# A transformer block on one core: batch 0's chain and self attention placed among batch 1's cross tiles, and its experts around batch 1's chain

**Profile.** The page is one execution under the profiler, slowest core; times in us unless marked ns, Lnnn a source line. Parts: engine busy times, 40 slices in busy tenths (PEclk is TensorE's granted clock), DMA queues, the critical chain, the costliest instruction groups (busy, mean ns, idle before and its releaser), DMA issues.

```text
span 233.7 us, 6380 instructions
## 1 busy us (share of the span) xinstructions
PE 198.9 (85%) x2553; PEld 137.8 (59%) x2553; DVE 143.1 (61%) x262; ACT 150.8 (65%) x346; POOL 76.0 (33%) x110
## 2 busy tenths in 40 slices
PE   4799897989898989898886566687499999999995
PEld 1355263545454555454453243257298999999994
DVE  5392889989897979898224594759624631222111
ACT  4768664889887879898975363016825466656662
POOL 6127599897995119810101000204000400000000
PEclk9999999999999999999999965557859999999999
DMA  6934233363463322787037660000000000000000
GB/s 144 309 138 176 79 90 90 98 238 121 104 195 107 89 83 75 233 253 230 11 93 226 185 220 4 0 0 0 3 0 0 3 0 1 15 0 3 0 3 11
DMA packets 8686, 21.22 MB, mean 91 GB/s; under 512 B 1664, under 2 KB 2784, under 8 KB 8656
## 3 DMA queue, kind: packets, MB, share of 16 engines
q1 hardware_dynamic: 7344, 19.47, 27.2%
q0 software_dynamic: 592, 0.74, 1.3%
q10 hardware_dynamic: 720, 0.59, 0.7%
HBM read 17.52 MB, written 3.28 MB: 89 GB/s over the span
## 4 chain that ended last, share of the span: by engine, by line
PE 63%; DVE 18%; ACT 11%; issue 3%; DMA 2%; ACTq 1%; POOL 0%; DVEq 0%
PE ps L1415 12%; PE ps L1385 12%; PE ps L1162 11%; PE ps L1143 8%; DVE mx L565 6%; PE ps L1105 4%; ACT ex L941 4%; PE ps L1019 4%; DVE sm L670 2%; DMA wks<-in_wk 2%; ACT qst L930 2%; PE ps L1026 2%; PE ps L1038 1%; PE ps L1342 1%; DVE cT L668 1%
## 5 line engine op out<-in xcount | busy, mean ns | idle before, releaser
L565 DVE TENSOR_REDUCE mx<-ps 128x2 f32<-128x1024 f32 x64 | 75.5, 1222 | 13.2 <-PE ps L1105 13.2
L941 ACT ACTIVATE ex<-ps 128x512 f32<-128x512 f32 x128 | 70.2, 595 | 16.1 <-PE ps L1143 12.0
L980 ACT ACTIVATE cT<-ps,b1s 128x128 f32<-128x128 f32 x128 | 36.5, 369 | 26.1 <-PE ps L1385 26.1
L1162 PE MATMUL ps<-ex,vau 128*9 128x128 f32 x1024 | 40.3, 274 | 0.9 <-ACT ex L941 0.6
L1415 PE MATMUL ps<-kst,cT 128*128 128x128 f32 x256 | 35.5, 283 | 2.1 <-ACT cT L980 2.1
L1385 PE MATMUL ps<-xT,w1s 128*128 128x128 f32 x256 | 36.2, 287 | 0.0
L759 DVE SCALAR_TENSOR_TENSOR xs<-ps,wr,xs 128x128 f32<-128x128 f32 x32 | 11.2, 351 | 39.6 <-PE ps L1415 39.6
L1415 PEld LDWEIGHTS ps<-kst,cT 128*128 128x128 f32 x256 | 32.5, 199 | 2.5 <-ACT cT L980 2.5
L1385 PEld LDWEIGHTS ps<-xT,w1s 128*128 128x128 f32 x256 | 33.3, 203 | 0.3
L1143 PE MATMUL ps<-qst,kst 64*128 64x128 bf16 x512 | 25.5, 217 | 6.3 <-ACT ex L941 6.1
L1162 PEld LDWEIGHTS ps<-ex,vau 128*9 128x9 f32 x1024 | 21.7, 90 | 15.5 <-ACT ex L941 11.6
(11 more groups left out here) (204 smaller groups left out, 232.5 us busy)
## 6 DMA issues: line engine op xcount, KB each, us to landing
kst<-parts_d SPq DMA_DIRECT2D x84, 64.0 KB
w1s<-in_w SPq DMA_DIRECT2D x8, 512.0 KB, 4.4
kst<-in_w SPq DMA_DIRECT2D x8, 512.0 KB, 4.5
parts_d<-w1s SPq DMA_DIRECT2D x4, 768.0 KB, 4.1
cT<-in_ctxT SPq DMA_DIRECT2D x3, 512.0 KB, 5.7
cT<-in_ctxT SPq DMA_DIRECT2D x2, 256.0 KB, 4.8
picks<-in_pick ACTq DMA_DIRECT2D x1, 384.0 KB, 5.2
qkvs<-in_qkvw POOLq DMA_DIRECT2D x1, 192.0 KB, 3.5
```

What stands on the lines that cost most here:

```text
L565: dve.tensor_reduce(out=mx2[:, b, 2 * pair:2 * pair + 2, f], in_=ps[:, bank:bank + 2, :], axis=AX.X, op=ALU.max).then_inc(s["redA"], 1)
L941: act.activation(ex[:, e % NE, :], ps[:, EBANK["exp", e], :], ACT.Exp, scale=SCALE).then_inc(s["exp"], 1)
L980: act.activation(hid[j % AHEAD][:, n, :], ps[:, j % 2, 128 * n:128 * n + 128], ACT.Gelu, bias=b1s[:, FC * e + n:FC * e + n + 1]).then_inc( ...
L1162: last = pe.matmul(ps[32 * j:32 * j + DK + 1, 7, 128 * hg:128 * hg + 128], vau[:, NK * b + c, GH * hg + j, :], ex[:, (2 * t + j % 2) % NE, ...
```

**Timings so far.**

- median of three runs: 235.16 us (235.13 to 235.8)
- profiled execution, own time: 235.68 us
- its span: 233.7 us
- mean granted clock of PE: 0.934
- busy share PE, DVE, ACT, POOL: 85%, 61%, 65%, 33%
- chain that ended last: PE 63%, DVE 18%, ACT 11%, issue 3%

**Reference program.**

```python
x = x + xattn(layernorm(x), ctx, ctx)   # q, k, v projections; scores / sqrt(8); minus row maximum;
                                        # softmax; clip(attn, 1e-12); renormalise; @ v; out projection
x = x + attn(layernorm(x))              # qkv, rotary, alibi bias by distance, softmax, @ v, projection
h = layernorm(x)
logits = -dist2(h, keys) + h @ rw.T + rb
w = softmax(top4(logits))
x = x + sum_over_top4(w * (gelu(h @ w1[e].T + b1[e]) @ w2[e].T + b2[e]))
```

**Patch.** The jobs of batch 0's chain become entries of the maxima's ring (`RING_AT`), each in one of the two slots, issued by PE after a unit and taken by DVE in the ring's order. Batch 0's self attention goes into tiles 52 to 63 (`self_first`), on ring slots. The turn of the maxima is issued one tile earlier. After the tiles, batch 0's expert steps stand around batch 1's chain and self attention: GELUs 0 to 6 come before batch 1's exponentials, eight hidden buffers take the place of four, and the up products use banks 2-3, the down products banks 0-1. Copies of transposed weights and of v move from ACT to DVE. The POOL's order of the tables and of its maxima terms changes.

```diff
+        hid += [ex[:, i, :].rearrange("p (f t) -> p f t", f=FC) for i in range(4)]
-        AHEAD = 4
-        NORMS_AT = {34: "norms", 38: "kmxT", 44: "bound"}
+        N_HID = 8
+        N_EARLY = 7
+        SELF = [2, 3, 0, 1, 4, 5, 6, 7]
+        RING_AT = {32: "norms", 35: "kmxT", 38: "bound", 46: "sums", 50: "count", 51: "clip",
+                   52: "heads", 54: "proj", 56: "normed", 58: "qkv", 60: "qkT"}
 ...
+            return out + [("pair", 0), ("pair", 1)]
-                if t % 8 == 7 and t + 1 < TILES:
+                if t % 8 == 6 and t + 2 < TILES:
                     out.append(("turn", t // 8 + 1))
-        CHECK = TILES - 10
+        LEAST_AT, CLIP_AT = 37, 39
+        SELF_EXP_AT = {54: 0, 55: 1, 56: 2, 57: 3}
 # DVE
-            for u in range(N_UNITS):
-                maxima(u)
 ...
-            lowest(0)
-            check(0)
-            flagged(0)
-            clip_path(0)
-            normalise(0, 0, 0)
 ...
+            for job in JOBS:
+                kind, u = job
+                bank = 2 * SLOT[job]
+                if kind == "unit":
+                    maxima(u)
+                    if u == 47:
+                        lowest(0)
+                    if u == 49:
+                        check(0)
+                    if u == 55:
+                        normed(1, [0])
 ...
+                if kind == "sums":
+                    sums_in(0, bank)
+                if kind == "count":
+                    flagged(0, bank)
 ...
+                if kind == "qkT":
+                    qk_turned(0, bank)
 # DVE, after the tiles
+            logits_in(0)
+            rotate(1, 6)
+            qk_turned(1, 7)
+            ranks(0)
+            route(0)
             self_unit(4)
+            weighted(0)
             self_unit(5)
+            weighted(1)
 ...
 # ACT
                 exps(t, 0)
-                if t % 8 == 7 and t + 1 < TILES:
-                    rows(t // 8 + 1)
                 exps(t, 1)
+                if t % 8 == 6 and t + 2 < TILES:
+                    rows(t // 8 + 1)
+                if t in SELF_EXP_AT:
+                    self_exp(SELF_EXP_AT[t])
 ...
+            for j in range(N_EARLY):
+                gelu(j)
+            for u in range(NG, 2 * NG):
+                self_exp(u)
+            for j in range(N_EARLY, B * E):
+                gelu(j)
 # PE
+            def self_first(t):
+                if t == 52:
+                    slot_free(("pair", 0))
+                    scores2(0)
+                    scores2(1)
+                if t == 53:
+                    slot_free(("pair", 1))
+                    scores2(2)
+                    scores2(3)
+                if 56 <= t < 60:
+                    turn_weights(t - 56)
+                if 58 <= t < 62:
+                    attend(t - 58)
+                if t == 63:
+                    turn_sums2(0)
             for t in range(TILES):
                 scores(t)
 ...
+                if t + 8 + LEAD in RING_AT:
+                    ring_job(t + 8 + LEAD)
+                self_first(t)
                 if t:
                     values(t - 1)
-                first_batch(t)
 # PE, after the tiles
             turn_heads2(0)
+            sums_out(1, 4)
             project_out2(0)
+            count_good(1, 5)
             turn_normed2(0)
+            clip_path(1, [5, 6, 7, 4])
 ...
             up(0)
+            turn_heads(1, 5)
+            up(1)
+            project_out(1, ps[:, 5, 128:256])
+            logits(0)
+            up(2)
+            turn_normed(1, ps[:, 5, 256:384])
+            up(3)
+            project_qkv(1, 6)
+            up(4)
+            up(5)
+            turn_qk(1, 7)
+            lower(0)
+            for u in range(NG, 2 * NG):
+                scores2(u)
+            up(6)
+            lower(1)
+            up(7)
+            lower(2)
+            turn_weights(4)
+            lower(3)
+            turn_weights(5)
+            up(8)
+            attend(4)
+            lower(4)
 ...
```

More of the change, by code:

```diff
@@ L177, in build @@
         d_fg, d_fc, d_fs = ([sem(f"d_{n}{b}") for b in range(B)] for n in ("fg", "fc", "fs"))
-        f_C, f_Cc, f_sc, f_ex, f_max, f_pv, f_add, f_end, f_clr = ([sem(f"s_f_{n}{b}") for b in range(B)] for n in (
-            "C", "Cc", "sc", "ex", "max", "pv", "add", "end", "clr"))
+        f_C, f_Cc, f_sc, f_ex, f_max, f_pv, f_add, f_end, f_done, f_clr = ([sem(f"s_f_{n}{b}") for b in range(B)] for n in (
+            "C", "Cc", "sc", "ex", "max", "pv", "add", "end", "done", "clr"))
         s = {n: sem("s_" + n) for n in (
@@ L235, in build @@
         DJOBS = down_jobs()
-        DBANK = {job: 2 + i % 2 for i, job in enumerate(DJOBS)}
+        DBANK = {job: i % 2 for i, job in enumerate(DJOBS)}
         DBEFORE = {job: DJOBS[i - 2] for i, job in enumerate(DJOBS) if i >= 2}
-        LOGITS = [3, 6]
         V_BANK = [2, 3, 2, 3, 5, 6, 4, 5]
@@ L472, in _ @@
             rstds(1, 0, 1)
+            max_terms(6)
             bias_in(0)
-            rstds(2, 1, 2)
+            max_terms(7)
+            rstds(2, 0, 1)
+            rstds(3, 1, 2)
             bias_in(1)
-            rstds(3, 0, 1)
             route_exp(0)
@@ L579, in maxima, with normalise, sums_in @@
                     dve.tensor_tensor(m[:, :, 2], mxr[:], m[:, :, 1], ALU.subtract).then_inc(s["mpad"], 1)
-            def normalise(b, bank, before):
-                dve.wait_ge(s["oT"], before + b + 1)
+            def normalise(b, bank, again=False):
                 o = ps[:, bank, :].rearrange("p (n g c) -> p n g c", n=NG, g=GH)
                 r4 = rec[:, b, :].rearrange("p (n g) -> p n g", n=NG)
-                link(dve.reciprocal(r4, o[:, :, :, DK]))
-                dve.tensor_tensor(cn[:, b, :].rearrange("p (n g d) -> p n g d", n=NG, g=GH), o[:, :, :, 0:DK],
-                                  r4.unsqueeze(3).broadcast_to([128, NG, GH, DK]), ALU.mult).then_inc(s["cn"], 1)
+                first = dve.reciprocal(r4, o[:, :, :, DK])
+                if again:
+                    first.then_inc(f_done[b], 1)
+                    dve.wait_ge(f_done[b], 1)
+                else:
+                    link(first)
+                return dve.tensor_tensor(cn[:, b, :].rearrange("p (n g d) -> p n g d", n=NG, g=GH), o[:, :, :, 0:DK],
+                                         r4.unsqueeze(3).broadcast_to([128, NG, GH, DK]), ALU.mult)
+            def sums_in(b, bank):
+                dve.wait_ge(s["oT"], 2 * b + 1)
+                link(dve.tensor_copy(sumq[:, b, :].rearrange("p (n g) -> p n g", n=NG),
+                                     ps[:, bank, :].rearrange("p (n g c) -> p n g c", n=NG, g=GH)[:, :, :, DK]))
+                normalise(b, bank).then_inc(s["cn"], 1)
             def lowest(b):
@@ L626, in clip_path @@
                                 q = slice(32 * j, 32 * j + DK + 1)
-                                last = dve.tensor_tensor(facc[q, :], facc[q, :], ps[q, 4 * b + 2, 0:128], ALU.add)
+                                last = dve.tensor_tensor(facc[q, :], facc[q, :], ps[q, banks[1], 0:128], ALU.add)
                             last.then_inc(f_add[b], 1)
@@ L698, in _ @@
             k_parts(3)
-            for u in range(N_UNITS):
-                maxima(u)
[L701 to L707, removed]
-            lowest(0)
-            check(0)
-            flagged(0)
-            clip_path(0)
-            normalise(0, 0, 0)
[L714 to L720, removed]
+            for job in JOBS:
[9 more added lines that the diff above has]
+                        normed(1, [0])
+                if kind == "norms":
+                    norms_max(bank)
+                if kind == "kmxT":
+                    norms_over_all(bank)
+                if kind == "bound":
+                    bound_terms(bank)
+                if kind == "sums":
+                    sums_in(0, bank)
+                if kind == "count":
+                    flagged(0, bank)
+                if kind == "clip":
+                    clip_path(0, [bank, bank + 1, bank, bank])
+                if kind == "heads":
+                    heads_turned(0, bank)
+                if kind == "proj":
+                    dve.wait_ge(s["tab"], 1)
+                    project_in(0, 0, ps[:, bank, 0:128])
+                if kind == "normed":
+                    normed_turned(1, [0], ps[:, bank, 0:128])
+                if kind == "qkv":
+                    rotate(0, bank)
+                if kind == "qkT":
+                    qk_turned(0, bank)
             x2 = qsq[:].rearrange("p (b d) -> p b d", b=B)
@@ L768, in weighted @@
                     dve.wait_ge(s["b2a"], b + 1)
-            self_unit(0)
-            self_unit(1)
+            for u in range(NG):
+                self_unit(u)
+            lowest(1)
+            for u in range(NG):
+                weights_back(u)
+            sums2(0)
+            normalise2(0)
             dve.wait_ge(s["pv"], TILES)
             dve.tensor_copy(oS[:, 1, :], ps[:, 7, :]).then_inc(s["oS"], 1)
```

(238 more changed lines are left out.)

186 lines of the change are left out of this document (66 added, 120 removed).

**Forecast.** It took nearly full PE, DVE and ACT to bound the cross tiles, and a latency chain at half clock the stretch behind. Saving 19 us behind and paying 4.5 us in the tiles gave near 220, stated as 219.5 us, range 212 to 227.

**Outcome.** Change in run time: -6.8%.

| | before | after |
|---|---|---|
| median | 235.14 us (234.58 to 237.92, 6 runs) | 223.65 us (219.32 to 225.82, 6 runs) |
| profiled execution, own time | 235.68 us | 222.80 us |
| its span | 233.7 us | 220.9 us |
| mean granted clock | 0.934 | 0.976 |

The ratio is 0.9322, 95% interval 0.9253 to 0.9391.

What follows compares the result with a forecast made beforehand.

Steps and rivals of the forecast that it cites:

- 83 us behind the cross tiles, 19 less than before: After the cross tiles: experts, other products, first input, waits and output sum to 83 us, against about 102 before.
- The 57 us of experts: Behind the cross tiles: 64 groups of eight matmuls at 0.89 us each need 57 us.
- The first expert's input: Behind the cross tiles: 4 us until the first expert has its input.
- Batch 1's other products: Behind the cross tiles: about 12 us, estimated from their durations in the timeline.
- The output: At the kernel's end: 3 us of output.
- 7 us for waits and low clock: Behind the cross tiles: 7 us while ACT changes between GELU and 16 exponentials of 0.39 us.
- The jobs of batch 0's chain, 6 us: Cross tiles: 5.5 us of small DVE operations, and eight jobs taking ring slots; 6 us for both after the slack.
- 0.5 us for the last twelve tiles: Last twelve tiles: 16 exponentials more on ACT, 12 x 1.19 + 5 = 19.5 us, against about 19 before.
- 2 us from the turns: Cross tiles: turning the maxima a tile earlier returns 2 us.
- Net 4.5 us in the cross stretch: Cross tiles: jobs, last twelve tiles and earlier turns together cost 4 to 5 us more.
- the clock as the whole story: After the tiles: most of the 11 to 16 us gain is clock; holding it returns 9 us or more; no chance given.
- The path to a slower kernel: Jobs stall ring and tiles 1.5 us each, half clock through sixteen experts adds 28 us: near 245 us; slower 0.05.

**Why the prediction was right.**

The main cause, shown: batch 0's experts run while batch 1's chain waits, and batch 0's chain and self attention no longer stand behind the cross tiles. From the last cross values to the end the kernel before takes 102.6 us, the changed one 84.6. With the experts put back behind batch 1's chain and all else as changed, it takes 92.9 us and the kernel 230.77 us. So the cover is worth 8.3 us there (10.7 us by the ratios of the times) and the work moved away 9.7. The cover costs nothing in the tiles, which take the same time with it and without it to 0.2 us. The moved work costs 7.4 us in the tiles (the last values start 98.9 us after tile 0 with it and with the turns of the maxima where they were, 91.5 us in the kernel before), so it brings about 2.3 us net. The earlier turns bring 2.6 us. The 7.4 and the 2.6 rest on one run. At full clock, held by fillers (unused products of the identity matrix) in both kernels, the stretch behind the tiles takes 97.3 us before and 80.0 us after: 17.3 us of difference with no low clock in either.

The prediction was 219.5 us, range 212 to 227; the median is 223.65 us and the ratio corresponds to 0.9322 x 235.14 = 219.2 us. Its own terms, 19 us off and 4.5 us on, give 220.7 us and not 219.5; the 1.2 us have no reason. By its steps:

- **83 us behind the cross tiles, 19 less than before.** Measured 84.6 and 18.0. The 57 us of experts hold. The first expert's input took 5.7 us (136.3 to 142.0) where 4 were allowed, a serial path of copy, projection, variances, POOL's power of 0.57 us, normalisation and transpose. Batch 1's other products come to about 12 us, as allowed, if the experts count as 57: with the fillers PE is busy for 70.6 us behind the first expert's start, of which about 1.8 are fillers. The output takes 2.4 us, where 3 were allowed.
- **7 us for waits and low clock.** The terms above leave 7.5 us for it. The clock was 0.50 for 3.4 us from 142 us and for 6.8 us from 159 us. With 23 fillers in the two waits ahead of them it stayed at full speed, and 80.0 us were needed in place of 84.6: 4.6 us are the clock's in the profiled execution. The wait near 155 us was put down to ACT's changes between GELU and exponentials; it is also DVE's, as PE idles 1.68 us there for a weighted add.
- **The jobs of batch 0's chain, 6 us, in small operations and in DVE waiting for the next unit of maxima.** (The jobs share the two PSUM slots through which those units reach DVE.) Tiles 36 to 52 took 4.9 us more with the earlier turns, and tile 52 came 5.5 us later than in the kernel before with the turns put back. The size held, but the second half of the reasoning did not: DVE's waits for units were 2.8 us in 84 to 114 us after, while DVE was idle 3.5 us in 84 to 112 us before. What grew are the small operations between the reductions, from 0.8 us (20 reductions, 28 us) to 4.1 us (19 reductions, 30 us). That a slot taken by a job was filled again while DVE worked on the job would explain the waits; no run tests it.
- **0.5 us for the last twelve tiles.** The term was too small: 1.9 us (21.6 us against 19.7). The floor of 19.5 us (its own terms give 19.3) counted ACT alone. In the same tiles PE carries batch 0's self-attention scores, 1.06 us for two units, and ACT waits 0.87 and 0.86 us right behind the two pairs; it is busy 9.86 of 10 us only from 120 us on.
- **2 us from the turns.** Tile 24 came 1.9 us earlier; with the turns put back alone the last values came 2.6 us later.
- **Net 4.5 us in the cross stretch.** Measured 4.8 us from tile 0, 5.2 with a later start. That this sum came out so near is partly luck: the last twelve tiles cost 1.4 us more than allowed, and the jobs and turns together about 1.1 us less.

A rival reading, the clock as the whole story, falls. In the kernel before, 57 fillers held the clock at 1.00 and brought 2.9 us at the median and 5.3 us behind the tiles. The clock costs both kernels about the same there (5.3 and 4.6 us), though it was low for 30.7 us before and for 10.2 us after: before, much of it fell on a chain in which PE also waited (busy 7.45 of 10 us at 140 to 150 us), after, most of it on experts that kept PE fully busy (6.00 of 6 us at 160 to 166 us).

The path to a slower kernel (jobs of 1.5 us each, the clock at half speed through sixteen experts) did not open: a job cost 5.5 / 8 = 0.7 us, and from 166 to 210 us PE was busy without a break at a clock of 1.00.

The Trainium skill (TensorE: Matmul & The Clock Gate, What's actually happening) says that the clock is gated to half rate by default and that activity releases it. The fillers agree: unused products alone took the mean clock of the kernel before from 0.934 to 1.00.

**What to carry to other kernels.**

A serial chain of small operations behind a throughput stage is paid twice, in idle engines and in what waits behind it. Putting the next stage's independent work over the chain was the larger gain here (8.3 us, at no cost in the tiles). Hiding a chain under the stage before helps less when that stage is full: 9.7 us won behind it, 7.4 us paid in it. Count the hiding price as the small operations' own time on the fullest engine, and sum every engine's load in the tiles that receive the work. Before crediting a gain to the clock, hold the clock up with unused products in the waits and see what is left. A microsecond of low clock cost more here where PE was fully busy than where it also waited for others.

**What the runs showed of the hardware.**

- A filler product of two fp32 128x128 operands is two matmul instructions and moves the next work by about 0.23 us at full clock (26 of them span 6.07 us), not the 0.11 us of one instruction. 117 of them in the waits of the kernel before made it 5 us slower, 57 made it 2.9 us faster.
- Low clock is not lost time by itself. In the kernel before the clock was at 0.50 for 30.7 us behind the tiles, and holding it at 1.00 brought 5.3 us there; in the changed kernel it was for 10.2 us, and holding it brought 4.6 us.
- Each change of ACT between GELU and exponential cost one table load of 1.28 us; after the one at 156.37 us the next activation began 0.01 us later (156.37 + 1.28 to 157.66). The Trainium skill (ScalarE: Activation LUTs, What ACT_TABLE_LOAD costs) gives about 1283 ns for the load, which the trace agrees with, and a drain of about 1380 ns on top, of which this trace shows nothing: the load at 156.37 us began 0.02 us after the last GELU, and the one at 167.01 us as soon after the last exponential.
